# A decoder layer on eight cores: epsilon of the heads' mean squares as a 33rd column

### What does this kernel compute?

```python
# differential attention (16 heads of 32 values), its heads normed by their mean square
attn = attn1 - lambda_full * attn2                     # B, T, H, 32
rms = rsqrt(mean(attn * attn, axis=-1, keepdims=True) + 1e-5)
attn = attn * rms * subln_weight * (1.0 - LAMBDA_INIT)
x = layernorm(x + attn.reshape(B, T, 512) @ Wo.T)
# then: cross-attention to ctx_2048 with biases, layer norm; ternary-quantized gated FFN, layer norm
```

### Which lines change?

`squares` becomes eight rows of 33 values instead of 256 values. Column 32 is set to epsilon once, at the start, by POOL; DVE's product takes the factor 1/32, so that DVE's sum over 33 columns is the mean square with epsilon, and POOL's scale-and-add with its semaphore goes. `squares` had also staged the bias `b_v`; that row now lies in the still unused `av`.

```diff
+        b_v_row = av[0:1, 0:CH]
...
-        squares = sb("squares", [P, 256], f32)
+        squares = sb("squares", [P, 8, 33], f32)
...
-            act.dma_start(squares[0:1, :], b_v.unsqueeze(0)).then_inc(s_const, 16)
+            act.dma_start(b_v_row, b_v.unsqueeze(0)).then_inc(s_const, 16)
...
-                                              + [(neg_half, -0.5), (round_col[:, :], -ROUND), (bias16[:, :], 0.0), (scale_row, W_UP)]):
+                                              + [(neg_half, -0.5), (round_col[:, :], -ROUND), (bias16[:, :], 0.0), (scale_row, W_UP),
+                                                 (squares[:, :, 32:33], EPS)]):
...
                 elif kind == "R1B":
                     pool.wait_ge(ms_done.sem, ms_done.at(s))
-                    pool.tensor_scalar(msq[:, :], msq[:, :], 1.0 / 32, EPS, ALU.mult, ALU.add).then_inc(ms_scaled.sem, 1)
-                    pool.wait_ge(ms_scaled.sem, ms_scaled.at(s))
                     pool.tensor_tensor(rrms[:, s[2] % 2, :], msq[:, :], neg_half, ALU.pow).then_inc(rms_done.sem, 1)
...
                     dst = attn_heads(s[2])
-                    sq = squares[:, :].rearrange("p (t h e) -> p t h e", t=TB, h=4)
-                    linked(s, 0, dve.tensor_tensor(sq, dst, dst, ALU.mult))
+                    sq = squares[:, :, :].rearrange("p (t h) e -> p t h e", t=TB)
+                    if s[1:] == (0, 0):
+                        dve.wait_ge(s_rows, 7 + NB)
+                    linked(s, 0, dve.scalar_tensor_tensor(out=sq[:, :, :, 0:32], in0=dst, scalar=1.0 / 32, in1=dst, op0=ALU.mult,
+                                                          op1=ALU.mult))
```

More of the change, by code:

```diff
@@ L444, in decoder_kernel @@
         ms_done = Signal(sem("ms_done"), keys("dve", "R1B"))
-        ms_scaled = Signal(sem("ms_scaled"), keys("pool", "R1B"))
         rms_done = Signal(sem("rms_done"), keys("pool", "R1B"))
@@ L862, in step @@
                         act.activation(select[row:row + 6, :], ident[row:row + 6, row:row + 6], ACT.Copy, scale=W_UP)
-                    act.activation(bias_v[0:1, :], squares[0:1, :], ACT.Copy).then_inc(s_bias_hi, 1)
+                    act.activation(bias_v[0:1, :], b_v_row, ACT.Copy).then_inc(s_bias_hi, 1)
                     act.wait_ge(s_bias_t, 1)
@@ L1177, in step @@
                     dve.wait_ge(s_bias_hi, 1)
-                    dve.tensor_tensor(bias_v[32:33, :], squares[0:1, :], bias_v[0:1, :], ALU.subtract)
+                    dve.tensor_tensor(bias_v[32:33, :], b_v_row, bias_v[0:1, :], ALU.subtract)
                     dve.wait_ge(s_bias_hi, 2)
```

### What did one profiled run look like?

How to read it: one execution, slowest core, us unless ns; L and a number is a source line. 1 busy time by engine, 2 the same in 40 slices (tenths; PEclk the granted TensorE clock), 3 DMA queues, 4 the chain that set the end, 5 groups by cost and what they waited for, 6 DMA issues and landing times.

```text
span 344.1 us, 6597 instructions; the slowest of 8 cores (338.6 to 344.1 us)
## 1 busy us (share of the span) xinstructions
PE 310.2 (90%) x2496; PEld 184.7 (54%) x2496; DVE 246.3 (72%) x478; ACT 248.0 (72%) x435; POOL 123.6 (36%) x91
## 2 busy tenths in 40 slices
PE   0794899999998887899999999999999999999993
PEld 0571389876565444334433433375647665788741
DVE  0471897988998899978988999966530667293833
ACT  2487098899998697999987999977777893134300
POOL 9946386998897699510300000000000001000000
PEclk9998689999999999999999999999999999999999
DMA  6999057689789431623260064500024200000101
GB/s 155 291 319 201 16 192 240 163 301 256 260 249 275 124 127 52 225 63 122 69 209 0 3 195 143 183 3 0 0 63 124 61 3 0 3 0 2 59 4 61
DMA packets 17905, 41.42 MB, mean 120 GB/s; under 512 B 2897, under 2 KB 9042, under 8 KB 17490
## 3 DMA queue, kind: packets, MB, share of 16 engines
q1 hardware_dynamic: 17296, 40.97, 39.4%
q10 hardware_dynamic: 578, 0.04, 0.1%
HBM read 33.59 MB, written 1.05 MB: 101 GB/s over the span
## 4 chain that ended last, share of the span: by engine, by line
PE 55%; DVE 15%; DMA 7%; POOL 7%; issue 6%; ACT 6%; SPq 1%; POOLq 0%; DVEq 0%
PE ps_v L741 7%; PE ps_s L721 7%; PE ps_s L804 7%; PE ps_a L804 6%; PE ps_a L696 6%; PE ps_f L603 6%; POOL area_prob L1023 5%; DMA area_prob<-in_wa 4%; PE ps_a L821 4%; DVE mcol L1191 4%; PE ps_f L804 4%; DVE mcol L1188 2%; ACT area_prob L953 2%; PE ps_s L821 2%; DMA area_ops<-qk_l 2%
## 5 line engine op out<-in xcount | busy, mean ns | idle before, releaser
L953 ACT ACTIVATE area_prob<-ps_s 128x512 f32<-128x512 f32 x192 | 103.9, 619 | 16.5 <-PE ps_s L721 11.2
L1191 DVE TENSOR_REDUCE mcol<-ps_a 128x1 f32<-128x512 f32 x128 | 80.8, 682 | 6.9 <-PE ps_a L696 6.8
L1023 POOL TENSOR_TENSOR area_prob<-area_prob 128x1024 f16<-128x1024 f32 x32 | 60.6, 1917 | 14.8 <-ACT area_prob L953 14.8
L1061 POOL TENSOR_TENSOR rstd<-var,small 128x1 f32<-128x1 f32 x8 | 5.6, 702 | 131.5 <-DVE var L1093 131.5
L1188 DVE TENSOR_REDUCE mcol<-ps_a 128x2 f32<-128x512 f32 x64 | 40.6, 680 | 11.2 <-PE ps_a L691 10.7
L696 PE MATMUL ps_a<-area_ops 127*128 127x512 f16 x128 | 41.9, 381 | 1.8 <-DVE mcol L1191 1.3
L721 PE MATMUL ps_s<-area_ops 128*128 128x512 f16 x128 | 41.8, 380 | 1.6 <-DMA area_ops<-mrow 0.7
L691 PE MATMUL ps_a<-area_ops 127*128 127x256 f16 x128 | 23.8, 299 | 5.7 <-DMA area_ops<-qk_l 4.8
L880 ACT ACTIVATE area_act<-area_act,small 128x1024 f32<-128x1024 f32 x24 | 27.2, 1176 | 0.0
L887 ACT ACTIVATE w<-area_act,round_col 128x1024 fp8e4<-128x1024 f32 x24 | 27.1, 1175 | 0.0
L869 ACT ACTIVATE area_act<-area_act 128x1024 f32<-128x1024 f32 x24 | 25.6, 1080 | 0.0
(11 more groups left out here) (217 smaller groups left out, 690.2 us busy)
## 6 DMA issues: line engine op xcount, KB each, us to landing
area_act<-in_w_ffn SPq DMA_DIRECT2D x48, 512.0 KB, 4.8
area_ops<-qk_h SPq DMA_DIRECT2D x32, 128.0 KB, 2.5
area_prob<-in_wa SPq DMA_DIRECT2D x4, 512.0 KB, 11.8
area_ops<-qk_l SPq DMA_DIRECT2D x16, 128.0 KB, 2.5
hid<-in_xT SPq DMA_DIRECT2D x2, 512.0 KB, 7.5
area_prob<-in_wa SPq DMA_DIRECT2D x1, 1024.0 KB, 14.9
hid<-in_ctx_in SPq DMA_DIRECT2D x2, 512.0 KB, 7.4
area_act<-in_wa SPq DMA_DIRECT2D x1, 1024.0 KB, 13.1
```

Of the source, the lines that this page charges most:

```text
L953: act.activation(prob32[t % N32][:, half * BANK:(half + 1) * BANK], bank(s), ACT.Exp, scale=SCALE)\
L1023: pool.tensor_tensor(prob_lo[t % NPL], prob32[t % N32], prob_hi[t % N32], ALU.subtract)\
L1191: dve.tensor_reduce(mcol[:, g, n:n + 1], bank_a(s), AX.X, ALU.max).then_inc(a_free.sem, 1)
```

### What were the times without the change?

| | before |
|---|---|
| median of 3 executions (lowest to highest) | 346.53 us (345.41 to 346.61) |
| the profiled execution: its time / span of its slowest core | 345.92 / 344.1 us |
| spans of the eight cores | 338.6 to 344.1 us |
| busy: PE, DVE, ACT, POOL | 90%, 72%, 72%, 36% |

### Faster or slower?

The kernel now needs 1.2% more time.

| | before | changed |
|---|---|---|
| median (lowest of 6 executions) | 346.57 us (345.41) | 350.47 us (348.6) |
| ratio to before, 95% interval | | 1.0116 (1.009 to 1.0141) |
| the profiled execution: its time / span of its slowest core | 345.92 / 344.1 us | 350.55 / 348.8 us |
| spans of the eight cores | 338.6 to 344.1 us | 340.3 to 348.8 us |
| busy: DVE, POOL | 246.3, 123.6 us | 248.1, 120.7 us |

The changed kernel is slower by about 4 us.

A forecast was written before the change was run, and what follows sets the result against it. From 60 to 143 us the kernel was taken as bound by PE and DVE taking turns, with almost nothing waiting for POOL. Terms -0.6 and -0.2 against +0.3 gave -0.5 us: 346.1 us, range 344.7 to 347.5.

The forecast's parts named there:

- DVE's 0.66 us wait for the power would shrink by about 0.6 us: DVE's sum of squares waited 0.7 us, once, for the previous quarter's power; about 0.6 us of that should go.
- the transpose's 0.4 us: A PE transpose waited 0.4 us for the normed heads; forecast to shrink by up to 0.3 us, counted as -0.2.
- The other removals only shorten work that nobody waits for: Of eight removed POOL scale-and-adds, 0.28 us each, one lay on the chain that ended last; the others would gain nothing.
- DVE's product and sum cost 0.5 us more, 0.3 us of it on the path: Eight products 0.05 to 0.07 us longer each, sums perhaps 0.01 us each; DVE on the chain about half the time.
- The memset at the start is free: The extra POOL memset at the start was said to lie where POOL has slack, with no time counted.
- Slower by the longer products, at 347.2 us: Strongest slower case: at 85 to 143 us longer products delay maxima, PE loses 0.5 us; slower by over 0.5%: chance 0.11.

### Why was the prediction wrong?

I forecast 346.1 us, no difference that matters, within 344.7 to 347.5 us; the median was 350.47 us, 1.0116 of before, and outside that range. The main cause of the outcome is the removal of GpSimd's (POOL's) operation itself, through the time at which POOL's next operations begin. With that operation put back in the changed kernel the ratio to before was 0.9998 (0.9972 to 1.0023); with it left out of the old kernel and nothing else touched it was 1.0112 (1.0038 to 1.0187). It shows in two ways. POOL holds DVE up at other places, which costs a core about 1.4 us and follows from the removal. And on the slowest core PE waits for a late DMA, whose tie to the removal is open.

- **DVE's 0.66 us wait for the power would shrink by about 0.6 us: right, but paid back.** The wait disappeared, and so did the transpose's 0.4 us. On five of eight cores in the first profile of the changed kernel DVE's product one step ahead took 2.00 us in its place, for 0.42, since POOL's subtraction had begun ahead of it (0.27 us on core 1) and held it to its end. On the other three the addition that opens the next quarter was held 1.15 to 1.31 us, for 0.2 to 0.7 us before; the same addition a quarter later was held 0.8 us, for 0.9 to 1.3 us before.
- **The other removals only shorten work that nobody waits for: the step that failed.** It is true that nobody waits for that work by a semaphore. But POOL's subtractions and multiplies and DVE's operations with two operands in SBUF hold each other up, and that shows as a longer operation and not as a wait. The forecast put the effect of POOL's earlier steps on DVE at nothing. In three later quarters (b0 quarter 3, b1 quarters 2 and 3) POOL's multiply of the heads now begins ahead of DVE's product instead of behind it, and the product takes 0.72 us for 0.42 on nearly every core. Together a core without the DMA wait needed 79.4 to 80.2 us from the first product to the last, where six of eight cores had needed 78.1 to 78.5 us. With the product replaced by an operation with a single operand, and POOL's operation still out, the ratio was 1.0022 (0.9994 to 1.005), and that operation took 0.42 us even inside a subtraction. That kernel has also lost two long products that the old one had, so the ratio alone does not size the new holds.
- **DVE's product and sum cost 0.5 us more, 0.3 us of it on the path: an overestimate.** The product with the factor took 416 to 425 ns where it wasn't held, as the plain one did; the sum over 33 columns took 428 ns for 420. Eight of them make 0.06 us.
- **The memset at the start is free: right.** The kernel with POOL's operation put back still had it, and was as fast as before.
- **Slower by the longer products, at 347.2 us: the right side, the wrong mechanism, and too small.** Products did get longer, but by the other engine's timing. The holds and the DMA wait of the slowest core were missing from the sum: the mean over all cores rose by 1.9 us in one session (340.8 to 342.7 us) and by about 3 us in the other (344.0 us, against 341.0 us from a third session), and the mean of the slowest core by 3 to 5 us.

The time counts the slowest of eight cores, and its excess over the mean is only partly explained. In kernels without POOL's operation (the changed one twice, the old one without it, the changed one with it back ahead of the first quarter alone) 6 of 32 profiled cores stood 1.8 to 2.6 us for the first operand DMA of stage 2, against 0.3 to 0.4 us on all 24 profiled cores with it, and the slowest core of each such profile was one of these. On the slowest core of the changed kernel's first profile the stretch from first to last product took 84.1 us, against 78.5 us on the slowest core before. Of these 5.6 us, by my estimate, 1.4 us are the holds, 2.2 us the DMA wait (2.6 for 0.4 us), and the 2 us that are left go with PE's granted clock, which stood at 0.50 from 120 to 124 us, behind the wait. With the one-operand operation 1 of 8 cores had the wait, 1.6 us. Why the DMA comes late there isn't shown: on the core that stood 2.6 us the transfers were issued 0.05 us behind the start of the last maximum of stage 1, as on the others, but the last of them took 4.7 us to land, for 2.4 us. That this wait belongs to the removal rests on these counts alone, and stays open; one execution with the operation put back had a lone slow core too, 347.3 us. It stayed, on 2 of 8 cores, with POOL's operation put back ahead of the first quarter only (ratio 1.0105, 1.0009 to 1.0201), where no core had the 2.0 us product, so it doesn't hang on that product.

What the profile before had shown: the product's row on the slowest core read 416/425/1,750 ns (least, median, longest). An operation of fixed shape that takes four times its median on one occasion, with no wait noted, was the sign that DVE and POOL meet here. In the profile before two of eight cores already had the second 2.0 us product, and needed 79.6 and 80.4 us for the stretch.

The Trainium skill, "SBUF — State Buffer", section "SBUF: two separate sides", says that DVE and GpSimd share a pair of ports as an exclusive lock, taken for a whole instruction by the one that starts first, where a DVE operation has two SBUF inputs and the GpSimd operation reads SBUF. By that rule a DVE product that starts within a subtraction waits for its end; the trace agrees: the product that began at 64.36 us ended at 66.36 us, the subtraction at 66.08 us. It does not agree for POOL's power, which reads two operands from SBUF as well: a product of the kernel before that began at 64.12 us, inside a power that lasted until 65.10 us, took its usual 0.42 us. Here the measurement decides, and only the subtractions and multiplies count as holding DVE.

### What carries over to other kernels?

An engine's saving is not free because nobody waits for it: it moves its next operations, and if those share something with another engine, the order in which the two meet can turn. Before removing work from GpSimd, lay its timeline beside VectorE's and look at which two-operand operations stand within half a microsecond of the start of a long GpSimd operation; a row whose maximum is far above its median names them. To test whether timing or work costs the time, put a dummy of the removed operation back.

### What did the runs show of the hardware?

- The hold is no matter of both engines being busy. POOL's power, two SBUF operands of 8 columns and 1.64 to 2.1 us long, never held DVE: a 128x512 product at 63.12 us (0.69 us, core 1 of the changed kernel) and the product of squares at 64.12 us before (0.42 us) ran inside one. POOL's subtraction over 1,024 columns (1.89 us) and multiply over 256 (0.61 us) did hold it: the product took 2.00 and 0.72 us.
- It goes both ways: POOL's multiply took 0.81 to 0.85 us beside DVE's operations, for 0.61; the scale-and-add of b0 quarter 0 took 0.74 us (core 4 before), for 0.20 us later on.
- The granted clock of TensorE fell in one execution and stayed in another whose rows just ahead of it were the same: PE's rows of core 1 from 95 to 132 us agree to 0.02 us between the two kernels. The windows of the changed kernel and then of the one before (PE, PEld, DVE, ACT, POOL busy and counts, granted clock, DMA share, GB/s):

```profile
128.00:132.00 4.00, 2.22 (x50) 1.82 (x50) 3.86 (x9) 2.42 (x5) 3.92 (x3) 1.00 0.07 16
132.00:136.00 4.00, 4.00 (x13) 1.90 (x14) 3.79 (x8) 3.08 (x6) 2.61 (x3) 0.57 0.76 198
```

```profile
128.00:132.00 4.00, 2.22 (x50) 1.83 (x51) 3.86 (x9) 2.40 (x5) 3.78 (x3) 1.00 0.08 18
132.00:136.00 4.00, 3.33 (x16) 1.42 (x16) 3.79 (x9) 3.61 (x8) 3.60 (x5) 1.00 0.80 202
```

- After PE had stood 2.61 us for the DMA, core 4 of the changed kernel ran from 120 to 124 us at a granted clock of 0.50, the lower of the two levels, 1.2 GHz. Such a wait does not always bring it: with POOL's operation left out of the old kernel one core stood 2.6 us at the same place and kept 1.00.

```profile
120.00:124.00 4.00, 3.38 (x15) 2.22 (x16) 1.91 (x7) 2.32 (x5) 1.17 (x1) 0.50 0.77 236
```
